# A second weight threshold moved midway into the last LayerNorm statistics, and its comparison, a diagonal and one more normalised tile given to GpSimd

## The chip, the cores and the metric

One core of a Trainium2 chip runs the whole program. The metric is the device time of one execution in microseconds, as the median of several runs. The engines are named as the profile names them: PE (TensorE matmul), PEld (its weight load), DVE (VectorE), ACT (ScalarE), POOL (GpSimd), SP (the queue that issues most transfers).

## What is computed

The input `x` holds 4 sequences of 1024 tokens of 128 columns. After a LayerNorm without weights, an attention branch and a feed-forward branch are added to it:

```python
xn = _layernorm(x)
# attention: folded LoRA weights, batch norm over all tokens, causal softmax, two projections
xa = einsum('btc,dc->btd', xn, W_attn + (A @ B)); xa = batchnorm(xa) * gamma + beta
att = softmax(causal(q @ k.T / sqrt(C))); y = (att @ v) @ W_proj.T @ (W_proj + pA @ pB).T
# feed-forward: both weights are ternary
def absmean(W):
    gamma = mean(abs(W)) + 1e-6
    return sign(W) * minimum(round(abs(W / gamma)), 1.0)      # -1, 0 or 1
h = gelu(xn @ absmean(W_fc).T); h = layernorm(h) * ln_w + ln_b   # 512 wide
out = x + y + h @ absmean(W_proj_ffn).T
```

A ternary weight is `(w > t) - (w < -t)` with the threshold `t = 0.5 * gamma`. The kernel makes it with two instructions: a comparison `below = w < -t`, and one that subtracts `below` from `w > t`.

## The kernel before

Tokens stand in 32 tiles of 128, in 8 groups of 4 (`GT`). Each engine has a list of instructions written out by hand; the order within an engine is the program's, and semaphores join the engines. There are two stages. In the first, all tiles are normalised and transposed, the weights are prepared and the first feed-forward tiles run. In the second, PE goes through a fixed stream of feed-forward units, query groups and attention units.

LayerNorm statistics come in six blocks (`LN_BLOCKS`): four of 4 tiles, and two, numbers 4 and 5, of 8 tiles. For each, DVE (`ln_block`, lines 604 to 621) runs one bn_stats and one bn_aggr per tile and then two small instructions, `ln_arg` (L618) and `ln_nmean` (L620). POOL (`ln_norm`, lines 323 to 338) waits for `ln_arg`, raises it to the power -0.5 (`ln_r`, L328), multiplies (`ln_nb`, L330), and then normalises those tiles of each group that ACT doesn't take (L337). How many ACT takes of each group's four is `ACT_TILES` (L437 on ACT). PE (`ln_products`, lines 838 to 850) waits for both, transposes the group and adds to a Gram matrix; ACT and DVE then take the transposed group from PSUM as a high half (`x_hi`, L442) and a low half (`x_low`, L588).

The weights: `threshold(k)` on DVE (L593 to L597) waits for a sum that PE makes (`thr_sum`; L895 and L900) and writes two one-column thresholds. `quantise(k)` (L601, L602) makes the ternary weight from them, k=0 for the first feed-forward weight, k=1 for the second. For the second, DVE also reduces `ln_w` to its maximum (L670), spreads it on a diagonal (`lnw_diag`, L673), PE sums it over the partitions (L904), and `lnw_scales` (L625 to L631) makes the scales `lnw_s` in four one-column instructions. POOL then multiplies the ternary weight by `lnw_s` into `w_ln` (L389), which stands in its order behind its first `split_low` (L358, a 128x1024 subtraction). PE sums `w_ln` (L915) ahead of `ln_products(7)`. Behind that stand, on ACT, `x_hi(7)`, gelu of tiles 6 and 7, `g_high(3)` (L459); on POOL, `split_low(3)`, `w_lo` (L382), the inverse deviations (L365 to L367), `split_low(4)` and a chain of small instructions for the batch norm (L394 to L403), on which ACT's scaled weights (L506) and PE's `folded_weights` wait.

In the kernel before, DVE does `ln_block(4)`, `threshold(0)`, `quantise(0)`, `x_low(2)`, `ln_block(5)`, the reduction, the diagonal, `threshold(1)`, `quantise(1)`, `prep_weights()`, `x_low(4)`, `f_stats(0)`, `lnw_scales()`, in this order (lines 664 to 679). POOL does `ln_norm(4)` and `ln_norm(5)` with nothing between them (lines 346 and 347).

Of the kernel before, what the change touches and what calls it, by code (L numbers as in the profile page):

```python
# [6 lines left out]
F32, F16, BF16, I32 = mybir.dt.float32, mybir.dt.float16, mybir.dt.bfloat16, mybir.dt.int32  # L7
ALU = mybir.AluOpType
ACT = mybir.ActivationFunctionType
AXX = mybir.AxisListType.X  # L10

P = 128
BATCH, T, C, R, H = 4, 1024, 128, 64, 512
TOKENS = BATCH * T
NT = TOKENS // P
GT = 4
NG = NT // GT
QT = T // P
HC = H // P
LN_EPS, BN_EPS, Q_EPS = 1e-5, 1e-5, 1e-6  # L20
# [32 lines left out]

LN_BLOCKS = [(0, 4), (4, 8), (8, 12), (12, 16), (16, 24), (24, 32)]
LN_BLOCK_OF = [next(i for i, (a, b) in enumerate(LN_BLOCKS) if a <= GT * g < b) for g in range(NG)]
ACT_TILES = [3, 3, 3, 3, 3, 2, 2, 2]
XN_SLOTS = 4
XT_BANKS = [5, 6]
UP_BANKS = 4
# [14 lines left out]
W_FC, W_PF, W_QKV, W_QKVT, W_O, W_OT, W_COLS = 0, 512, 1024, 1408, 1792, 1920, 2048  # L74
# [4 lines left out]
def block_kernel(nc, x_d, w_d, lora_d, out_d):  # L79
    x_v = x_d.rearrange("b (n p) c -> p (b n) c", p=P)  # L80
    out_v = out_d.rearrange("b (n p) c -> p (b n) c", p=P)
    with ExitStack() as ctx:
        def sb(name, shape, dt=F32):
            return ctx.enter_context(nc.sbuf_tensor(name, shape, dt))

        def sem(name):
            return ctx.enter_context(nc.semaphore(name))
# [3 lines left out]
        w_sb = sb("w_sb", [P, W_COLS + N_COLS])  # L91
        lora_sb = sb("lora_sb", [R, L_END])
        ident = sb("ident", [P, P])
# [214 lines left out]
        def _(pool):  # L308
# [14 lines left out]
            def ln_norm(k):  # L323

                first, end = LN_BLOCKS[k]
                block_tiles = slice(first, end)
                pool.wait_ge(ln_arg_done, k + 1)
                seq.link(nc.gpsimd.tensor_tensor(ln_r[:, block_tiles], ln_arg[:, block_tiles], neg_half[:, 0:end - first], ALU.pow))  # L328
                pool.wait_ge(ln_nmean_done, k + 1)
                nc.gpsimd.tensor_tensor(ln_nb[:, block_tiles], ln_nmean[:, block_tiles], ln_r[:, block_tiles],  # L330
                                        ALU.mult).then_inc(ln_nb_done, 1)
                pool.wait_ge(ln_nb_done, k + 1)
                for g in range(first // GT, end // GT):
                    wait(pool, gram_done, g + 1 - XN_SLOTS)
                    for t in range(ACT_TILES[g], GT):
                        n = GT * g + t
                        nc.gpsimd.tensor_scalar(xn_ring[:, g % XN_SLOTS, t, 0:C], x_sb[:, n, :], ln_r[:, n:n + 1],  # L337
                                                ln_nb[:, n:n + 1], ALU.mult, ALU.add).then_inc(xn_pool, 1)
# [5 lines left out]
            seq.settle()  # L344

            ln_norm(4)
            ln_norm(5)

            def split_low(k):
# [234 lines left out]
        def _(dve):  # L584
# [6 lines left out]
            def threshold(k):  # L591

                dve.wait_ge(thr_sum, k + 1)  # L593
                for part, sign in enumerate((1.0, -1.0)):
                    seq.mark(nc.vector.tensor_scalar(thr[:, 2 * k + part:2 * k + part + 1], banks[:, 3, 0:1],
                                                     sign * 0.5 / (H * C), sign * 0.5 * Q_EPS, ALU.mult, ALU.add))
                seq.settle()  # L597

            def quantise(k, src, dst):

                seq.link(nc.vector.tensor_scalar(below[:], src, thr[:, 2 * k + 1:2 * k + 2], None, ALU.is_lt))  # L601
                return nc.vector.scalar_tensor_tensor(dst, src, thr[:, 2 * k:2 * k + 1], below[:], ALU.is_gt, ALU.subtract)  # L602

            def ln_block(k, between=()):


                first, end = LN_BLOCKS[k]
                dve.wait_ge(x_in[k], 16)
                for n in range(first, end + 1):
                    if n < end:  # L610
                        seq.mark(nc.vector.bn_stats(ln_st[:, n, :], x_sb[:, n, :]))  # L611
                    if n > first:
                        seq.settle(1 if n < end else 0)
                        seq.mark(nc.vector.bn_aggr(ln_mv[:, n - 1, :], ln_st[:, n - 1, :]))
                for g in between:
                    x_low(g)
                seq.settle()
                nc.vector.tensor_scalar(ln_arg[:, first:end], ln_mv[:, first:end, 1], 1.0 / (XS * XS), LN_EPS / (XS * XS),  # L618
                                        ALU.mult, ALU.add).then_inc(ln_arg_done, 1)
                nc.vector.tensor_scalar(ln_nmean[:, first:end], ln_mv[:, first:end, 0], -1.0, None,  # L620
                                        ALU.mult).then_inc(ln_nmean_done, 1)

            def lnw_scales():

                dve.wait_ge(lnw_all, 1)  # L625
                seq.link(nc.vector.tensor_reduce(lnw_abs[:, 1:2], banks[:, 2, 0:P], axis=AXX, op=ALU.max))
                seq.link(nc.vector.tensor_scalar(ffn_scale[:, 0:1], lnw_abs[:, 1:2], 1.0 / ZS, 1e-30, ALU.mult, ALU.max))
                seq.link(nc.vector.reciprocal(ffn_scale[:, 1:2], ffn_scale[:, 0:1]))
                for c in range(HC):
                    last = nc.vector.tensor_scalar(lnw_s[:, c:c + 1], lnw_c[:, c:c + 1], ffn_scale[:, 1:2], None, ALU.mult)  # L630
                last.then_inc(lnw_done, 1)  # L631

            def f_stats(m):

# [18 lines left out]
            def prep_weights():  # L653
# [11 lines left out]
            threshold(0)  # L665
            quantise(0, w_sb[:, W_FC:W_FC + H], wq_fc[:]).then_inc(wq_fc_done, 1)
            x_low(2)
            ln_block(5, (3,))
            dve.wait_ge(w_in, 16)
            seq.link(nc.vector.tensor_reduce(lnw_abs[:, 0:1], lnw_c, axis=AXX, op=ALU.max,  # L670
                                             apply_absolute_value=True))
            dve.wait_ge(consts, 1)
            nc.vector.tensor_scalar(lnw_diag[:], ident[:], lnw_abs[:, 0:1], None, ALU.mult).then_inc(lnw_spread, 1)  # L673
            threshold(1)
            quantise(1, w_sb[:, W_PF:W_PF + H], wq_pf[:].rearrange("p k c -> p (k c)")).then_inc(wq_pf_done, 1)
            prep_weights()
            x_low(4)
# [462 lines left out]
```

## Time and profile before

| | |
|---|---|
| median of 3 runs | 135.98 us (135.89 to 136.25) |
| the profiled execution | 136.15 us |
| its span | 134.4 us |
| PE busy | 122.3 us (91%) |
| DVE busy | 109.1 us (81%) |
| ACT busy | 110.9 us (83%) |
| POOL busy | 108.3 us (81%) |
| granted clock of PE, mean | 0.998 |

The span runs from the first to the last instruction recorded; the execution's own time is 1.75 us longer. Busy shares are means over two stages with different limits, so the stage about the change has to be read by itself, by the timeline of each engine, what ended its idle time, and the chain of work that ended last. In a timeline a row has the start in us, the time in us, engine, line, operation, tiles, and in brackets the idle time just before it with what ended it. "x4" is a run of four that are shown as one.

### The profile page before, as it was taken

To read this page: it belongs to the slowest core of one execution; us is meant where nothing else is said; L and a number is where in the kernel's file an instruction comes from. 1 tells how busy PE (TensorE), PEld (TensorE's weight loads), DVE (VectorE), ACT (ScalarE), POOL (GpSimd) and SP (SyncE) were. 2 spreads that over 40 slices of the span, in tenths; PEclk is the share of its full clock that TensorE was granted. 3 is DMA by queue.
4 is the path that set the end of the run, shared out by engine and by line. 5 is a ranking of instruction groups with operands and counts; after the bars stand their busy time and mean duration, and the time that the engine had idled before them with its cause. 6 is when DMAs were issued, how large, how long until landed. Compare 5 with 4: busy or idle time off the path is not lost.

```text
span 134.4 us, 3844 instructions
## 1 busy us (share of the span) xinstructions
PE 122.3 (91%) x1377; PEld 98.4 (73%) x1377; DVE 109.1 (81%) x370; ACT 110.9 (83%) x182; POOL 108.3 (81%) x104
## 2 busy tenths in 40 slices
PE   5978878999885899999999999999999999999980
PEld 5967666778475687777768877886787877888970
DVE  0698999999694779998997696895995998797970
ACT  4069899999995789999959989999979979999700
POOL 4188559999999999999998999887989989888000
PEclk9999999999999999999999999999999999999999
DMA  4999003579997599999999998999999999999955
GB/s 129 251 308 312 0 0 63 98 138 178 142 194 139 113 135 225 182 136 215 184 148 205 190 124 163 190 123 196 193 154 121 259 184 202 195 155 191 248 151 157
DMA packets 76386, 22.47 MB, mean 167 GB/s; under 512 B 67856, under 2 KB 76048, under 8 KB 76368
## 3 DMA queue, kind: packets, MB, share of 16 engines
q1 hardware_dynamic: 75616, 21.71, 91.1%
q10 hardware_dynamic: 752, 0.52, 1.4%
q8 instruction: 11, 0.18, 0.5%
q14 instruction: 7, 0.06, 0.2%
HBM read 3.35 MB, written 2.10 MB: 41 GB/s over the span
## 4 chain that ended last, share of the span: by engine, by line
PE 63%; POOL 12%; DVE 10%; issue 5%; ACT 4%; DMA 3%; POOLq 0%; ACTq 0%
PE banks L1045 6%; PE banks L1035 6%; PE banks L1009 6%; PE banks L1011 6%; PE banks L1010 6%; PE banks L1036 6%; PE banks L928 4%; PE banks L933 4%; PE banks L929 4%; POOL e_split L358 3%; DMA x_sb<-x_dram 3%; DVE ln_st L611 3%; PE banks L877 2%; PE banks L878 2%; POOL ln_r L328 2%
## 5 line engine op out<-in xcount | busy, mean ns | idle before, releaser
L358 POOL TENSOR_TENSOR e_split<-e,e_split 128x1024 f16<-128x1024 f32 x33 | 70.0, 2133 | 6.0 <-ACT e L537 5.6
L755 DVE TENSOR_REDUCE nmax<-banks 128x1 f32<-128x1024 f32 (+7 forms) x32 | 22.9, 750 | 7.9 <-PE banks L1012 7.9
L537 ACT ACTIVATE e_split<-banks,nbias,amax 128x1024 f16<-128x1024 f32 (+7 forms) x32 | 25.4, 842 | 4.6 <-DVE nbias L759 4.4
L537 ACT ACTIVATE e<-banks,nbias,amax 128x1024 f32<-128x1024 f32 (+7 forms) x32 | 25.5, 849 | 0.0
L638 DVE BATCH_NORM_STATS2 fst<-e 128x6 f32<-128x512 f32 x32 | 20.4, 679 | 1.8 <-ACT e L451 1.8
L1035 PE MATMUL banks<-u_hi,eT 128*128 128x129 f16 x144 | 19.6, 220 | 0.0
L1036 PE MATMUL banks<-u_lo,eT 128*128 128x128 f16 x144 | 19.6, 219 | 0.0
L451 ACT ACTIVATE e<-banks 128x512 f32<-128x512 f32 x32 | 17.3, 596 | 0.7 <-PE banks L878 0.7
L459 ACT ACTIVATE e_split<-e 128x1024 f16<-128x1024 f32 x16 | 17.0, 1061 | 0.4
L928 PE MATMUL banks<-w_hi,eT 128*128 128x128 f16 x112 | 15.5, 219 | 1.0 <-DVE x_sb L650 1.0
L1010 PE MATMUL banks<-xT_lo,qT_hi 128*128 128x512 f16 (+3 forms) x48 | 15.6, 326 | 0.0
L1009 PE MATMUL banks<-xT_hi,qT_hi 128*128 128x512 f16 (+3 forms) x48 | 15.6, 325 | 0.0
L929 PE MATMUL banks<-w_lo,eT 128*128 128x128 f16 x112 | 15.5, 219 | 0.0
L1011 PE MATMUL banks<-xT_hi,qT_lo 128*128 128x512 f16 (+3 forms) x48 | 15.4, 326 | 0.0
L1035 PEld LDWEIGHTS banks<-u_hi,eT 128*128 128x128 f16 x144 | 14.1, 98 | 0.8
L1036 PEld LDWEIGHTS banks<-u_lo,eT 128*128 128x128 f16 x144 | 14.0, 98 | 0.0
L437 ACT ACTIVATE xn_ring<-x_sb,ln_nb,ln_r 128x128 f32<-128x128 f32 x21 | 9.0, 489 | 5.9 <-POOL ln_nb L330 5.8
L1045 PE MATMUL banks<-u_hi,eT 128*128 128x129 f16 x144 | 13.4, 220 | 0.0
L928 PEld LDWEIGHTS banks<-w_hi,eT 128*128 128x128 f16 x112 | 10.9, 98 | 3.0 <-DVE x_sb L650 2.0
L328 POOL TENSOR_TENSOR ln_r<-ln_arg,neg_half 128x4 f32<-128x4 f32 (+1 forms) x6 | 7.3, 1221 | 6.9 <-DVE ln_arg L618 5.5
L877 PE MATMUL banks<-wq_fc,xT_hi 128*128 128x512 f16 x32 | 12.2, 380 | 0.3 <-ACT e L451 0.3
L878 PE MATMUL banks<-wq_fc,xT_lo 128*128 128x512 f16 x32 | 12.1, 379 | 0.0
(169 smaller groups left out, 308.5 us busy)
## 6 DMA issues: line engine op xcount, KB each, us to landing
x_sb<-x_dram SPq DMA_DIRECT2D x4, 256.0 KB, 4.8
x_sb<-x_dram SPq DMA_DIRECT2D x2, 512.0 KB, 7.1
eT<-e_split SPq DMA_TRANSPOSE x64, 3.3
out_dram<-x_sb SPq DMA_DIRECT2D x4, 256.0 KB, 3.3
w_sb<-w_dram SPq DMA_DIRECT2D x1, 775.0 KB, 7.9
out_dram<-x_sb SPq DMA_DIRECT2D x1, 512.0 KB, 3.5
w_sb<-w_dram SPq DMA_DIRECT2D x1, 256.0 KB, 5.5
out_dram<-x_sb ACTq DMA_DIRECT2D x1, 256.0 KB, 3.0
```

Of the source, the lines that this page charges most:

```text
L358: nc.gpsimd.tensor_tensor(e_split[:, buf, 1, 0:width(k)], e32[:, buf, 0:width(k)], e_split[:, buf, 0, 0:width(k)], ALU.subtract).then_inc( ...
L537: last = nc.scalar.activation(to[:, P * first:P * (first + i + 1)], scores_of(a, first, i + 1), ACT.Exp, bias=nbias[:, a % S_BUFS, s:s + 1 ...
L638: nc.vector.bn_stats(fst[:, n, :], e32[:, m % E_BUFS, H * t:H * (t + 1)]).then_inc(fst_done, 1)
L755: seq.mark(nc.vector.tensor_reduce(nmax[:, k % S_BUFS, s:s + 1], scores_of(k, first, i + 1), axis=AXX, op=ALU.max, negate=True))
L928: mm(to, eT[:, buf, 0, HC * t + c, :], w_hi[:, c, :], start=(c == 0), stop=False)
L929: mm(to, eT[:, buf, 0, HC * t + c, :], w_lo[:, c, :], start=False, stop=False)
L1009: mm(to, qT_hi[:, query], xT_hi[:, keys], start=opens, stop=False, skip_group_check=True)
L1010: mm(to, qT_hi[:, query], xT_lo[:, keys], start=False, stop=False, skip_group_check=True)
L1011: mm(to, qT_lo[:, query], xT_hi[:, keys], start=False, stop=hi < end, skip_group_check=True)
L1035: mm(to, eT[:, buf, 0, first + j, :], u_hi[:, n, 0:SUM_COL], start=(j == 0), stop=False)
L1036: mm(to[:, 0:C], eT[:, buf, 0, first + j, :], u_lo[:, n, :], start=False, stop=False)
L1045: last = mm(to, eT[:, buf, 1, first + j, :], u_hi[:, n, 0:SUM_COL], start=False, stop=(j == i))
```

## The change

1. `ACT_TILES` gives group 4 two tiles on ACT and two on POOL, where it was three and one.
2. The reduction of `ln_w` to its maximum stands on DVE ahead of `ln_block(5)`, with a semaphore of its own.
3. `threshold(1)` stands inside `ln_block(5)`, ahead of the statistics of its fifth tile.
4. The diagonal and the comparison of the second weight (`below_pf`, a new tile) are POOL's, between `ln_norm(4)` and `ln_norm(5)`. DVE's `quantise(1)` waits for the comparison.
5. The thresholds have a semaphore `thr_done` in place of DVE's own counter.
6. The four one-column instructions for `lnw_s` are one of four columns.

```diff
-ACT_TILES = [3, 3, 3, 3, 3, 2, 2, 2]
+ACT_TILES = [3, 3, 3, 3, 2, 2, 2, 2]
@@ POOL
             ln_norm(4)
+            pool.wait_ge(lnw_max, 1)
+            nc.gpsimd.tensor_scalar(lnw_diag[:], ident[:], lnw_abs[:, 0:1], None, ALU.mult).then_inc(lnw_spread, 1)
+            pool.wait_ge(thr_done, 4)
+            nc.gpsimd.tensor_scalar(below_pf[:], w_sb[:, W_PF:W_PF + H], thr[:, 3:4], None, ALU.is_lt).then_inc(below_done, 1)
             ln_norm(5)
@@ DVE, threshold(k) and quantise(k)
-                    seq.mark(nc.vector.tensor_scalar(thr[:, 2 * k + part:2 * k + part + 1], banks[:, 3, 0:1],
-                                                     sign * 0.5 / (H * C), sign * 0.5 * Q_EPS, ALU.mult, ALU.add))
-                seq.settle()
+                    nc.vector.tensor_scalar(thr[:, 2 * k + part:2 * k + part + 1], banks[:, 3, 0:1],
+                                            sign * 0.5 / (H * C), sign * 0.5 * Q_EPS, ALU.mult, ALU.add).then_inc(thr_done, 1)
-                seq.link(nc.vector.tensor_scalar(below[:], src, thr[:, 2 * k + 1:2 * k + 2], None, ALU.is_lt))
-                return nc.vector.scalar_tensor_tensor(dst, src, thr[:, 2 * k:2 * k + 1], below[:], ALU.is_gt, ALU.subtract)
+                dve.wait_ge(thr_done, 2 * (k + 1))
+                if k == 0:
+                    seq.link(nc.vector.tensor_scalar(below[:], src, thr[:, 1:2], None, ALU.is_lt))
+                else:
+                    dve.wait_ge(below_done, 1)
+                return nc.vector.scalar_tensor_tensor(dst, src, thr[:, 2 * k:2 * k + 1], (below, below_pf)[k][:], ALU.is_gt, ALU.subtract)
@@ DVE, ln_block(k, between, midway) and lnw_scales
                 for n in range(first, end + 1):
+                    if n == first + GT:
+                        midway()
-                for c in range(HC):
-                    last = nc.vector.tensor_scalar(lnw_s[:, c:c + 1], lnw_c[:, c:c + 1], ffn_scale[:, 1:2], None, ALU.mult)
-                last.then_inc(lnw_done, 1)
+                nc.vector.tensor_scalar(lnw_s[:], lnw_c, ffn_scale[:, 1:2], None, ALU.mult).then_inc(lnw_done, 1)
@@ DVE, order
             x_low(2)
-            ln_block(5, (3,))
             dve.wait_ge(w_in, 16)
-            seq.link(nc.vector.tensor_reduce(lnw_abs[:, 0:1], lnw_c, axis=AXX, op=ALU.max,
-                                             apply_absolute_value=True))
-            dve.wait_ge(consts, 1)
-            nc.vector.tensor_scalar(lnw_diag[:], ident[:], lnw_abs[:, 0:1], None, ALU.mult).then_inc(lnw_spread, 1)
-            threshold(1)
+            nc.vector.tensor_reduce(lnw_abs[:, 0:1], lnw_c, axis=AXX, op=ALU.max, apply_absolute_value=True).then_inc(lnw_max, 1)
+            ln_block(5, (3,), midway=lambda: threshold(1))
+            dve.wait_ge(w_in, 16)
             quantise(1, w_sb[:, W_PF:W_PF + H], wq_pf[:].rearrange("p k c -> p (k c)")).then_inc(wq_pf_done, 1)
```

## Rows read from the trace of the kernel before

**Rows 1.** The page's chain that ended last, shares of the span by engine
```profile
PE 63%; POOL 12%; DVE 10%; issue 5%; ACT 4%; DMA 3%; POOLq 0%; ACTq 0%
```

**Rows 2.** Windows by stage: stretch, length, busy (x) of PE, PEld, DVE, ACT, POOL
```profile
31.10:46.10 15.00, 12.22 (x135) 9.16 (x133) 11.99 (x43) 12.54 (x21) 14.24 (x18) 1.00 0.93 150
46.10:134.40 88.30, 84.35 (x1074) 67.66 (x1074) 71.69 (x211) 74.69 (x112) 71.98 (x46) 1.00 1.05 178
```

**Rows 3.** The chain that ended last, in order of time: start, us, what
```profile
19.76 0.04 POOL ln_r L328
...
25.57 1.05 POOL w_ln L389
...
26.66 1.16 PE banks L915 x8
...
28.29 0.60 ACT xT_hi L442
...
31.05 0.49 POOL e_split L358
```

**Rows 4.** Timeline of POOL about the last two blocks
```profile
16.84 1.30 POOL L337 TENSOR_SCALAR xn_ring<-x_sb,ln_r,ln_nb 128x128 f32<-128x128 f32 x3
19.76 1.64 POOL L328 TENSOR_TENSOR ln_r<-ln_arg,neg_half 128x8 f32<-128x8 f32 x1 [1.61 <-DVE ln_arg L618]
...
21.78 1.73 POOL L337 TENSOR_SCALAR xn_ring<-x_sb,ln_r,ln_nb 128x128 f32<-128x128 f32 x4
23.48 2.13 POOL L358 TENSOR_TENSOR e_split<-e,e_split 128x1024 f16<-128x1024 f32 x1
```

**Rows 5.** Timeline of DVE about the last block and the second weight
```profile
17.68 0.26 DVE L611 BATCH_NORM_STATS2 ln_st<-x_sb 128x6 f32<-128x128 f32 x1
...
19.51 0.16 DVE L618 TENSOR_SCALAR ln_arg<-ln_mv 128x8 f32<-128x8 f32 x1
19.58 0.17 DVE L620 TENSOR_SCALAR ln_nmean<-ln_mv 128x8 f32<-128x8 f32 x1
19.66 0.15 DVE L670 TENSOR_REDUCE lnw_abs<-w_sb 128x1 f32<-128x4 f32 x1
...
20.04 0.22 DVE L595 TENSOR_SCALAR thr<-banks 128x1 f32<-128x1 f32 x2
20.29 0.49 DVE L601 TENSOR_SCALAR below<-w_sb,thr 128x512 f16<-128x512 f32 x1
20.81 0.75 DVE L602 SCALAR_TENSOR_TENSOR wq_pf<-w_sb,thr,below 128x512 f16<-128x512 f32 x1
...
24.83 0.58 DVE L630 TENSOR_SCALAR lnw_s<-w_sb,ffn_scale 128x1 f32<-128x1 f32 x4
```

**Rows 6.** Timeline of PE: the sum for the second threshold
```profile
17.10 0.28 PE L900 MATMUL banks<-wabs,ones 128*128 128x1 f32 x2
```

**Rows 7.** Groups of POOL by line and shape: busy us, mean ns, idle before
```profile
L373 POOL TENSOR_TENSOR x_sb<-x_sb,bias 128x512 f32<-128x512 f32 x8 | 10.2, 1270 | 0.0
...
L337 POOL TENSOR_SCALAR xn_ring<-x_sb,ln_r,ln_nb 128x128 f32<-128x128 f32 x11 | 4.8, 447 | 0.6
...
L367 POOL TENSOR_SCALAR f_rs<-f_r,ffn_scale 128x8 f32<-128x8 f32 x4 | 1.3, 313 | 0.4
```

**Rows 8.** Timeline of ACT: group 4, and the last transposed group
```profile
16.77 1.26 ACT L437 ACTIVATE xn_ring<-x_sb,ln_nb,ln_r 128x128 f32<-128x128 f32 x3 [0.58 <-POOL ln_nb L330]
...
28.29 0.60 ACT L442 ACTIVATE xT_hi<-banks 128x512 f16<-128x512 f32 x1 [0.24 <-PE banks L845]
```

**Rows 9.** The tile e_last: ns min/median/max of its two writes
```profile
L781 DVE TENSOR_TENSOR e_last<-e,e_split x2: 680/926/1172, 123.7 to 124.8; 128x512 f16<-128x512 f32 x2
```

**Rows 10.** Timelines of POOL and DVE where both read SBUF
```profile
14.82 1.64 POOL L328 TENSOR_TENSOR ln_r<-ln_arg,neg_half 128x8 f32<-128x8 f32 x1 [1.39 <-DVE ln_nmean L620]
...
15.42 0.75 DVE L602 SCALAR_TENSOR_TENSOR wq_fc<-w_sb,thr,below 128x512 f16<-128x512 f32 x1
...
122.23 2.13 POOL L358 TENSOR_TENSOR e_split<-e,e_split 128x1024 f16<-128x1024 f32 x1 [0.56 <-ACT e L537]
```

More of the change, by code:

```diff
@@ L113, in block_kernel @@
         below = sb("below", [P, H], F16)
+        below_pf = sb("below_pf", [P, H], F16)
         wq_fc = sb("wq_fc", [P, H], F16)
@@ L173, in block_kernel @@
         wq_fc_done, wq_pf_done = sem("wq_fc_done"), sem("wq_pf_done")
+        thr_done, below_done = sem("thr_done"), sem("below_done")
         ln_nmean_done = sem("ln_nmean_done")
@@ L179, in block_kernel @@
         wm_done, pf32_done = sem("wm_done"), sem("pf32_done")
+        lnw_max = sem("lnw_max")
         lnw_spread, lnw_all, lnw_done = sem("lnw_spread"), sem("lnw_all"), sem("lnw_done")
@@ L594, in threshold, with ln_block @@
                 for part, sign in enumerate((1.0, -1.0)):
-                    seq.mark(nc.vector.tensor_scalar(thr[:, 2 * k + part:2 * k + part + 1], banks[:, 3, 0:1],
-                                                     sign * 0.5 / (H * C), sign * 0.5 * Q_EPS, ALU.mult, ALU.add))
-                seq.settle()
+                    nc.vector.tensor_scalar(thr[:, 2 * k + part:2 * k + part + 1], banks[:, 3, 0:1],
+                                            sign * 0.5 / (H * C), sign * 0.5 * Q_EPS, ALU.mult, ALU.add).then_inc(thr_done, 1)
             def quantise(k, src, dst):
-                seq.link(nc.vector.tensor_scalar(below[:], src, thr[:, 2 * k + 1:2 * k + 2], None, ALU.is_lt))
-                return nc.vector.scalar_tensor_tensor(dst, src, thr[:, 2 * k:2 * k + 1], below[:], ALU.is_gt, ALU.subtract)
-            def ln_block(k, between=()):
+                dve.wait_ge(thr_done, 2 * (k + 1))
[4 more added lines that the diff above has]
+                return nc.vector.scalar_tensor_tensor(dst, src, thr[:, 2 * k:2 * k + 1], (below, below_pf)[k][:], ALU.is_gt, ALU.subtract)
+            def ln_block(k, between=(), midway=lambda: None):
                 first, end = LN_BLOCKS[k]
```

## The prediction

> **What bounds the kernel now.** I read the chain that ended last first. PE carries 63% of it, but POOL carries 12% and DVE 10% [rows 1], so there is more than one limit. The windows by stage show where. From 46.1 us on, PE is busy for 84.35 of 88.30 us: there PE's own work is the bound, in a fixed order. From 31.1 to 46.1 us POOL is busy for 14.24 of 15.00 us and PE only for 12.22 [rows 2]. The change edits the stretch from 16.7 to 26 us, so the question is how a shift made there reaches 46.1 us, and the chain in order of time answers it. POOL's `ln_r` of the last block starts at 19.76 us. On POOL there follow, without a gap, `ln_nb`, four normalised tiles, the first split and `w_ln` at 25.57. PE's sums of `w_ln` start at 26.66, the last group's transposes stand behind them, ACT's copy of that group starts at 28.29, and through two gelus and a split POOL is released at 31.05 [rows 3]. From there POOL runs in one piece to the batch norm's small instructions, on which ACT and PE wait; after that PE is the bound. So the start of `ln_r` at 19.76 decides. The timeline of POOL says what set it: POOL had been idle for 1.61 us, until DVE's `ln_arg` [rows 4].
>
> **What the change adds ahead of that point.** There are two conditions for `ln_r(5)` now, and the later one counts.
>
> DVE: the reduction and the two thresholds of the second weight move from behind `ln_arg` to ahead of it. Small instructions on DVE follow one another at 0.07 to 0.08 us (19.51, 19.58, 19.66), though each lasts 0.15 to 0.17 [rows 5]. So the reduction costs 0.08 and the two thresholds 0.14, as their pair lasts 0.22, one of 0.15 and one pitch of 0.07 [rows 5]. Sum 0.22. Bounds: 0 if they slip into gaps between statistics, and 0.45 if none of the three overlaps its neighbour (3 x 0.15). The rows of the same engine at the same place carry the pitch, so I take 0.22. Is there a wait in it? The fifth tile's statistics start at 17.68 [rows 5], some 17.8 after the reduction; PE's sum runs from 17.10 to 17.38 [rows 6]. Margin 0.4 us, no wait; if it were late, each 0.1 us would go to `ln_arg` in full. `ln_arg` gets to 19.73, and `ln_r`, which starts 0.25 behind it today (19.76 less 19.51), could start at 19.98.
>
> POOL: the fourth tile, the diagonal and the comparison go into the idle 1.61 us. Four tiles take 1.70 us from start to start (21.78 to 23.48 [rows 4]), 0.425 each; from 16.84 they end at 18.54. The diagonal is a tensor_scalar of the same shape as a tile: 0.42, so 18.96. For the comparison (tensor_scalar, 128x512, one scalar from a tile, f16 out) POOL has no row. Nearest: 8 columns take 0.313 and 128 columns 0.447 [rows 7], which is 1.1 ns a column; 384 more columns make 0.447 + 0.43 = 0.88. Bounds: about 0.49, if POOL were as quick as DVE's own comparison at 20.29 [rows 5], and 1.79, four times the 128-column row. The two-input 128x512 takes 1.27 [rows 7] and should be dearer than one input. I take 0.88: POOL is free at 19.8, before DVE's 19.98, and `ln_r` starts at 19.98, **0.22 us later than today**. With 1.04 both would be level; with more, POOL's own work is the later.
>
> **What it takes away, and where that goes.** DVE: the diagonal, the thresholds, the reduction and the comparison go from between `ln_nmean` and `quantise(1)`. Its second instruction starts now at about 19.9 in place of 20.81, 0.9 sooner. One instruction in place of four saves about 3 x 0.14 = 0.4 more (four last 0.58 together, one 0.15, so (0.58 - 0.15) / 3 is the pitch [rows 5]). DVE reaches the end of `lnw_scales` over 1.2 us earlier. But today it is done at 24.83 + 0.58 = 25.41, and POOL starts `w_ln` at 25.57, straight behind its split (23.48 + 2.13 = 25.61 [rows 4]): POOL's own order was last, not DVE. This gain is worth nothing on the path.
>
> ACT: one tile less of group 4 is worth about 0.4 us (three take 1.26 [rows 8]). ACT then keeps this lead to `x_hi(7)`, where it is idle for 0.24 us today, waiting for PE's transposes, which stand behind the sums of `w_ln` [rows 3, 8]. Its idle time grows to 0.24 + 0.4 + 0.22 = 0.86; nothing comes of it. Group 4 needs POOL's second tile, done by 16.84 + 2 x 0.43 = 17.7, and ACT's second, at the same time, where ACT's third is done at 18.0 today: PE starts the group some 0.3 earlier, which is no loss.
>
> PE: the diagonal is there at 19.0; today DVE can't begin it before 19.8 (19.66 + 0.15 [rows 5]), so PE's sum over it never waits longer than now. If POOL were late with it, the cover is that 0.8 us and DVE's time for it. No transfer is moved or added, and SP's queue is as it was. Behind POOL's new waits (the maximum, from 16.9, and the thresholds, from 18.0) only `ln_norm(5)` is queued, and both are met before POOL arrives there. Behind DVE's new wait for the comparison stand `prep_weights`, `x_low(4)` and the first statistics, all with 0.9 us more room than today.
>
> **The sum.** +0.22 on `ln_r(5)`, handed on link by link: `w_ln` 25.79, PE's sums 26.88, `x_hi(7)` 28.51, `split_low(3)` 31.27 (POOL would be free at about 25.79 + 1.05 + 2 x 2.1 = 31.0, so it follows ACT as today), batch norm, PE's stage. Profiled execution 136.15 + 0.22 = 136.37; it stands 0.17 above the median of the runs, so the median goes from 135.98 to 136.20 us. A measurement of this kernel tells about 0.3% (0.41 us) from no change.
>
> **Rivals.**
>
> (a) **DVE's second instruction and `ln_r` collide.** Both read SBUF, and by the times above DVE's `quantise(1)` starts at about 19.9 and POOL's `ln_r` at 19.98, just behind. What can that cost? The two writes of `e_last` are the same instruction with two SBUF inputs: one takes 680 ns and one 1172; the first starts at 123.7, the second 1.1 later, so the first is the slow one [rows 9], and it starts within POOL's split of 122.23 to 124.36 [rows 10]. So two readers of SBUF on DVE and POOL can hold each other up by 0.49 us. Against it: `wq_fc` ran in 0.75 us at 15.42 in the middle of POOL's `ln_r` of 14.82 to 16.46 [rows 10], as long as `wq_pf` took. But there POOL came first; here DVE does. If `ln_r` waits for the end of DVE's 0.75 us, it starts at about 20.6, and the total is 0.22 + 0.62 = 0.84: **136.8 us, slower**. It decides as soon as the comparison ends before `ln_arg` plus 0.25 (a comparison under 0.97 us).
> The Trainium skill, page "SBUF — State Buffer", section "Who interferes with whom", has this as a rule: a VectorE instruction with two SBUF inputs and a GpSimd instruction that reads SBUF share a port, and whichever starts first holds it to its end. By that rule, the trace agrees on `e_last` (0.49 us) and disagrees on `wq_fc`, which wasn't held up.
>
> (b) **The comparison is slow on POOL.** From 1.24 us on, the shift passes 0.41 us; at 1.27 it is 0.45, at the bound of 1.79 POOL is free at 20.75 and the shift is 0.97: 136.4 to **136.95 us, slower**. For it: POOL's power of 8 columns takes 1.64 us [rows 4], so its time depends on the operation. Against: its multiplications stand at about 1 ns a column.
>
> (c) **The relief of DVE and ACT reaches the end.** If `x_hi(7)` followed ACT's order and not PE's, the 0.4 would come back: 135.98 - 0.4 = **135.6 us**, and with DVE's lead below that. Against it stands every idle row above: ACT waited 0.24 us at `x_hi(7)`, POOL 1.61 at `ln_r`.
>
> (d) The change does not do what it says, as the moved instructions vanish into gaps of DVE: shift 0, 136.0 us. It goes with the forecast's class.
>
> **Chances.** Forecast (shift of 0.1 to 0.4, (d) with it): 0.46. (a): 0.28. (b): 0.16. (c): 0.10. So faster by over 0.3% 0.10, within 0.3% 0.46, slower by over 0.3% 0.44. The forecast's own range is 136.0 to 136.4 us. The range for 8 in 10 takes in (a) and (b) almost to its bound, and leaves most of (c) out: 135.8 to 136.9 us.
>
> **What would show it.** Right: `ln_r` of the last block starts at 19.9 to 20.1 us, DVE's `ln_arg` at 19.7, `wq_pf` near 19.9, `w_ln` at 25.8 behind a POOL with no gap, `x_hi(7)` at 28.5 with over 0.7 us of idle time before it. (a) shows as an `ln_r` of about 2.3 us or one that starts 0.6 behind its release. (b) shows as the comparison's own duration and no idle time ahead of `ln_r`. Wrong altogether would be a `w_ln` at 25.6 or sooner, or an end of the span that doesn't follow it.

## The result, and the profile after

The changed kernel takes 137.28 us (median of 10 runs, 136.69 to 138.29) against 136.05 us of the kernel before (10 runs). The ratio is 1.0102, 95% interval 1.008 to 1.0124: slower by 1.1 to 1.7 us, where +0.2 was forecast with a range up to 136.9. All ratios here are of the fast executions alone (without one of 137.56 us of the kernel before), so this one is not quite that of the two medians, 1.0090. The profiled execution took 137.41 us with a span of 135.6.

The timeline of POOL in the changed kernel, about the last two blocks, answers to [rows 4]:

```profile
16.61 1.74 POOL L340 TENSOR_SCALAR xn_ring<-x_sb,ln_r,ln_nb 128x128 f32<-128x128 f32 x4
18.32 0.61 POOL L352 TENSOR_SCALAR lnw_diag<-ident,lnw_abs 128x128 f32<-128x128 f32 x1
18.92 1.57 POOL L354 TENSOR_SCALAR below_pf<-w_sb,thr 128x512 f16<-128x512 f32 x1
20.45 1.66 POOL L331 TENSOR_TENSOR ln_r<-ln_arg,neg_half 128x8 f32<-128x8 f32 x1
...
22.51 1.73 POOL L340 TENSOR_SCALAR xn_ring<-x_sb,ln_r,ln_nb 128x128 f32<-128x128 f32 x4
24.20 2.13 POOL L367 TENSOR_TENSOR e_split<-e,e_split 128x1024 f16<-128x1024 f32 x1
26.50 1.04 POOL L398 TENSOR_TENSOR w_ln<-wq_pf,lnw_s 128x512 f32<-128x512 f16 x1 [0.17 <-DVE lnw_s L643]
```

The idle 1.61 us ahead of `ln_r` is gone. It holds the diagonal (0.61 us, I had 0.42) and the comparison (1.57 us, I had 0.88); `ln_r` starts straight behind them and no longer behind `ln_arg`. Further down there is a new idle time that the prediction excluded: `w_ln` waits 0.17 us for DVE's `lnw_s`. The timeline of DVE in the changed kernel, against [rows 5], says why:

```profile
17.68 0.19 DVE L604 TENSOR_SCALAR thr<-banks 128x1 f32<-128x1 f32 x2
...
19.64 0.16 DVE L632 TENSOR_SCALAR ln_arg<-ln_mv 128x8 f32<-128x8 f32 x1
19.71 0.17 DVE L634 TENSOR_SCALAR ln_nmean<-ln_mv 128x8 f32<-128x8 f32 x1
20.63 0.75 DVE L614 SCALAR_TENSOR_TENSOR wq_pf<-w_sb,thr,below_pf 128x512 f16<-128x512 f32 x1 [0.75 <-POOL below_pf L354]
...
24.65 1.71 DVE L643 TENSOR_SCALAR lnw_s<-w_sb,ffn_scale 128x4 f32<-128x4 f32 x1
```

The one instruction of four columns lasts 1.71 us, where four of one column lasted 0.58 together. It ends at 26.36, as POOL's split ends (24.20 + 2.13 = 26.33). And `wq_pf` starts at 20.63, 0.18 earlier than before and not 0.9, as it had to wait 0.75 us for POOL's comparison. The timeline of ACT in the changed kernel, at its tiles of the last block and at the last transposed group, against [rows 8]:

```profile
22.43 0.88 ACT L446 ACTIVATE xn_ring<-x_sb,ln_nb,ln_r 128x128 f32<-128x128 f32 x2 [0.40 <-POOL ln_nb L333]
...
29.22 0.60 ACT L451 ACTIVATE xT_hi<-banks 128x512 f16<-128x512 f32 x1 [1.27 <-PE banks L854]
```

At the last group it waited 1.27 us, 1.03 more than before. The lead that ACT got by its missing tile came to nothing, as forecast, but not here: it was gone at 22.43, where ACT waited 0.40 us for POOL's late `ln_nb`. The kernel before has no idle time there, and ACT starts these tiles 7.07 us behind the start of `wq_fc` (22.43 less 15.36) as against 7.09 (22.51 less 15.42). The 1.03 at the last group is the lateness of PE's group alone, where the prediction had the lead in it. The last stage by windows, in the changed kernel (columns as in [rows 2]):

```profile
46.10:135.60 89.50, 85.19 (x1077) 67.75 (x1075) 72.57 (x215) 75.48 (x113) 73.02 (x47) 1.00 1.05 178
```

PE is busy for 85.19 of 89.50 us: still the bound. From PE's sum over `m_diag` at its head to the span's end it is 88.4 us in the changed kernel (47.17 to 135.6) and 88.3 before (46.13 to 134.4), and 88.2 to 88.5 in every kernel of the table below. So what a kernel gains or loses is made before that point.

**One clock for all traces.** When the first stage gets going differs by up to 0.9 us between traces of nearly the same program (`wq_fc` on DVE starts between 14.50 and 15.42 us). So I count from that start. POOL's place against it isn't fixed: `ln_r` of block 4 starts 0.60 us ahead of it before and in e1_columns, and 0.77 ahead in the changed kernel's trace (14.59 and 15.36), so an `ln_r` that POOL's own work sets is 0.17 earlier there than it would be. Each number is one start less another from the timelines of the run; the last column is its ratio of times to the kernel before:

| run | ln_arg | ln_r | w_ln | PE's sum over m_diag | ratio (95%) |
|---|---|---|---|---|---|
| before | 4.09 | 4.34 | 10.15 | 30.71 | |
| changed | 4.28 | 5.09 | 11.14 | 31.81 | 1.0102 (1.0080 to 1.0124) |
| e1_columns | 4.29 | 5.26 | 11.10 | 31.76 | 1.0067 (1.0045 to 1.0089) |
| e2_compare | 4.28 | 4.52 | 10.80 | 31.38 | 1.0039 (1.0019 to 1.0058) |
| e3_both | 4.29 | 4.53 | 10.60 | 31.16 | 1.0015 (0.9996 to 1.0033) |
| e4_one | 4.09 | 4.33 | 10.38 | 30.96 | 1.0010 (0.9991 to 1.0028) |
| e9_two_op | 4.28 | 5.50 | 11.35 | 32.16 | 1.0083 (1.0058 to 1.0109) |
| e12_prep_first | 4.28 | 4.52 | 10.36 | 30.94 | 1.0011 (0.9994 to 1.0028) |
| e10_tiles | 4.08 | 4.33 | 9.74 | 30.31 | 0.9968 (0.9951 to 0.9984) |
| e11_tiles | 4.09 | 4.34 | 9.30 | 30.65 | 1.0005 (0.9986 to 1.0024) |
| e14_low_only | 3.63 | 3.88 | 10.28 | 30.84 | 1.0007 (0.9987 to 1.0028) |
| e13_low_late | 3.63 | 3.88 | 9.82 | 30.40 | 0.9996 (0.9978 to 1.0013) |
| e15_clear | 3.63 | 3.88 | 9.84 | 30.40 | 0.9997 (0.9971 to 1.0023) |

In the changed kernel `w_ln` is 0.99 us late: 0.75 at `ln_r`, the rest between `ln_r` and `w_ln`. PE's sum is 1.10 late, and the runs say 1.1 to 1.7. The 0.11 between them stays unexplained; in e9_two_op it is 0.25, in e1_columns 0.10, and at most 0.02 in the runs where `w_ln` is less late.

### The profile page after: what moved, and what is told of

It is laid out like the page before. It is cut to its first block, busy times and chain, and to the rows that moved or that the text cites. A ratio compares the mean times of both kernels' runs of the same rounds, so it can differ in the third digit from the quotient of the medians.

```text
span 135.6 us, 3841 instructions
## 1 busy us (share of the span) xinstructions
PE 122.8 (91%) x1377; PEld 99.3 (73%) x1377; DVE 109.5 (81%) x365; ACT 110.6 (82%) x181; POOL 110.9 (82%) x107
## 4 chain that ended last, share of the span: by engine, by line
PE 63%; POOL 13%; DVE 11%; ACT 4%; issue 3%; DMA 3%; POOLq 0%; DVEq 0%; ACTq 0%
PE banks L1054 6%; PE banks L1044 6%; PE banks L1018 6%; PE banks L1020 6%; PE banks L1045 6%; PE banks L1019 6%; PE banks L937 4%; PE banks L942 4%; PE banks L938 4%; POOL ln_r L331 3%; DMA x_sb<-x_dram 3%; POOL e_split L367 2%; PE banks L887 2%; PE banks L886 2%; DVE fst L650 2%
## 5 line engine op out<-in xcount | busy, mean ns | idle before, releaser
L367 POOL TENSOR_TENSOR e_split<-e,e_split 128x1024 f16<-128x1024 f32 x33 | 70.0, 2131 | 6.1 <-ACT e L546 5.6
L446 ACT ACTIVATE xn_ring<-x_sb,ln_nb,ln_r 128x128 f32<-128x128 f32 x20 | 8.5, 485 | 6.0 <-POOL ln_nb L333 6.0
L662 DVE SCALAR_TENSOR_TENSOR x_sb<-banks,f_rs,x_sb 128x128 f32<-128x128 f32 x32 | 9.6, 341 | 3.0 <-POOL f_rs L376 3.0
```

Source lines behind the costliest of these rows:

```text
L367: nc.gpsimd.tensor_tensor(e_split[:, buf, 1, 0:width(k)], e32[:, buf, 0:width(k)], e_split[:, buf, 0, 0:width(k)], ALU.subtract).then_inc( ...
```

## The experiments

**What the new instructions cost alone (e5_bench).** The kernel before with a tail of single instructions behind all its work. Each waits for the one before; only for the overlaps does one engine start just behind the other:

```diff
+            seq.link(nc.gpsimd.tensor_scalar(b_o16[:, 0:H], src, ptr, None, ALU.is_lt))
...
+            seq.link(nc.gpsimd.tensor_scalar(b_o16[:, 0:H], src, ptr, None, ALU.mult))
...
+            seq.link(nc.gpsimd.tensor_scalar(b_o32[:, 0:H], src, ptr, neg_half[:, 1:2], ALU.mult, ALU.add))
...
+            for i in range(4):
+                nc.gpsimd.memset(b_o32[:, H + i:H + i + 1], 0.0).then_inc(b_pool, 1)
+                seq.link(nc.gpsimd.tensor_tensor(b_o16[:], b_in[:], b_in16[:], ALU.subtract))
+                pool.wait_ge(b_dve, i + 2)
+            seq.link(nc.gpsimd.tensor_tensor(b_o32[:, 0:8], b_in[:, 0:8], neg_half[:], ALU.pow))
...
+            dve.wait_ge(b_pool, 1)
+            seq.link(nc.vector.tensor_scalar(b_out[:, 16:20], lnw_c, sc, None, ALU.mult))
...
```

> The kernel before, with a tail of instructions that measure costs by themselves; the tail lengthens the span, so only durations count. On POOL alone: comparison 128x512 to f16 (as in the change), to f32, multiplication 128x512 to f16 and f32, multiply-and-add with two scalars, comparison with an immediate, and 128x128 with one and with two operations. Theory: the comparison's 1.57 us in the changed kernel is its own cost, so it takes 1.5 to 1.6 alone, and a single multiplication of 128x128 about 0.6 where multiply-and-add takes 0.45. Rival: DVE's statistics beside it slow it; then it takes about 0.9 alone and 1.5 only in the last step, beside six statistics. On DVE: one instruction of 4 columns, of 1, of 3, and a two-input 128x512, each first with POOL idle and then just behind the start of a POOL subtraction 128x1024 (2.1 us). Theory: POOL holds up the 4 columns until its subtraction ends (2 us in place of 0.2), and the two-input one, but not 1 or 3 columns. Rival: the 4 columns are slow alone too (over 1 us), or 1 column is held up as well. Last, a power of 8 columns on POOL just behind the start of a two-input DVE instruction: 1.65 us if rival (a) of the prediction has no basis, 2.2 or more, or a later start, if it has.

The timeline of POOL in e5_bench, in its tail (L429 comparison to f16, L431 and L432 one multiplication to f16 and to f32, L433 multiply and add, L435 and L436 the same two of 128 columns, L439 the subtraction, L441 the power, L444 the comparison beside statistics):

```profile
132.48 1.58 POOL L429 TENSOR_SCALAR b_o<-b_in,neg_half 128x512 f16<-128x512 f32 x1 [6.19 <-DVE b_out L871]
...
135.81 1.58 POOL L431 TENSOR_SCALAR b_o<-b_in,neg_half 128x512 f16<-128x512 f32 x1
137.48 1.57 POOL L432 TENSOR_SCALAR b_o<-b_in,neg_half 128x512 f32<-128x512 f32 x1
139.16 0.76 POOL L433 TENSOR_SCALAR b_o<-b_in,neg_half 128x512 f32<-128x512 f32 x1
...
141.59 0.61 POOL L435 TENSOR_SCALAR b_o<-b_in,neg_half 128x128 f32<-128x128 f32 x1
142.31 0.44 POOL L436 TENSOR_SCALAR b_o<-b_in,neg_half 128x128 f32<-128x128 f32 x1
...
142.86 2.12 POOL L439 TENSOR_TENSOR b_o<-b_in 128x1024 f16<-128x1024 f32 x1
...
153.29 2.04 POOL L441 TENSOR_TENSOR b_o<-b_in,neg_half 128x8 f32<-128x8 f32 x1 [0.94 <-DVE b_out L883]
...
155.84 1.57 POOL L444 TENSOR_SCALAR b_o<-b_in,neg_half 128x512 f16<-128x512 f32 x1 [0.35 <-DVE b_out L886]
```

The comparison takes 1.58 us alone and 1.57 beside DVE's statistics: it is its own cost. A single multiplication of the same shape costs as much, 1.58 to f16 and 1.57 to f32, and multiply-and-add to f32, which does more, 0.76. My extrapolation started from the normalised tile, which is a multiply-and-add: the rows of 128 columns show the pair, 0.44 and 0.61, and the changed kernel's diagonal is the 0.61. The timeline of DVE in the same tail (L867 4 columns, L870 two inputs, both with POOL idle; L873 4 columns, L876 1 column, L879 3 columns, L882 two inputs, each inside POOL's subtraction):

```profile
130.50 0.23 DVE L867 TENSOR_SCALAR b_out<-w_sb,ffn_scale 128x4 f32<-128x4 f32 x1
...
131.28 0.75 DVE L870 SCALAR_TENSOR_TENSOR b_f<-b_in,ffn_scale,below 128x512 f16<-128x512 f32 x1
...
142.94 2.07 DVE L873 TENSOR_SCALAR b_out<-w_sb,ffn_scale 128x4 f32<-128x4 f32 x1 [10.66 <-POOL b_o L438]
...
145.51 0.21 DVE L876 TENSOR_SCALAR b_out<-w_sb,ffn_scale 128x1 f32<-128x1 f32 x1 [0.25 <-POOL b_o L438]
...
147.75 2.06 DVE L879 TENSOR_SCALAR b_out<-w_sb,ffn_scale 128x3 f32<-128x3 f32 x1 [1.77 <-POOL b_o L438]
...
150.31 2.59 DVE L882 SCALAR_TENSOR_TENSOR b_f<-b_in,ffn_scale,below 128x512 f16<-128x512 f32 x1 [0.25 <-POOL b_o L438]
...
153.06 0.74 DVE L884 SCALAR_TENSOR_TENSOR b_f<-b_in,ffn_scale,below 128x512 f16<-128x512 f32 x1
```

Four columns take 0.23 us alone and 2.07 inside the subtraction (142.86 to 144.98; the instruction ends at 145.01). One column is free of it, 0.21. Three columns are held as well, 2.06: there my expectation was wrong. The two-input instruction goes from 0.75 to 2.59. The other way round, POOL's power behind a two-input instruction of 153.06 took 2.04 in place of 1.64: rival (a) has a basis.

The Trainium skill, page "SBUF — State Buffer", section "Who interferes with whom", names as holders of the port that VectorE and GpSimd share not only instructions with two SBUF inputs but also a `tensor_scalar` that runs in a two-port mode. The Trainium skill's page "VectorE: DVE Perf Modes", section "What auto-detection actually checks", gives that mode to a single source and a destination in SBUF whose outermost non-unit dimensions are both even, or equal. By that rule four columns (even) and three (equal in source and destination) are held; one column has no such dimension, which I read as not held. The trace agrees, with 2.07, 2.06 and 0.21 us.

**Each of the two costs undone in the changed kernel.**

```diff
 e1_columns: one instruction for lnw_s -> four of one column again
-                nc.vector.tensor_scalar(lnw_s[:], lnw_c, ffn_scale[:, 1:2], None, ALU.mult).then_inc(lnw_done, 1)
+                for c in range(HC):
+                    last = nc.vector.tensor_scalar(lnw_s[:, c:c + 1], lnw_c[:, c:c + 1], ffn_scale[:, 1:2], None, ALU.mult)
+                last.then_inc(lnw_done, 1)
 e2_compare: the comparison on DVE again, the rest as changed
-            pool.wait_ge(thr_done, 4)
-            nc.gpsimd.tensor_scalar(below_pf[:], w_sb[:, W_PF:W_PF + H], thr[:, 3:4], None, ALU.is_lt).then_inc(below_done, 1)
...
-                    dve.wait_ge(below_done, 1)
+                    seq.link(nc.vector.tensor_scalar(below_pf[:], src, thr[:, 3:4], None, ALU.is_lt))
 e3_both: both
```

> The changed kernel with four one-column instructions for lnw_s again. Theory (POOL's split held the 4-column instruction for 1.5 us, and w_ln waited 0.2 us for it): lnw_s takes 0.58 for its four, w_ln starts straight behind the split, and the time is 0.2 us below the changed kernel's, about 1.1 us above the kernel before (ratio 1.008). Rival (the whole loss is the comparison on POOL): the time is the changed kernel's, ratio 1.010.

> The changed kernel with the second comparison back on DVE, in the same place of its order; diagonal, extra tile, early threshold and the 4-column instruction stay. Theory: ln_r of the last block starts 0.25 us behind ln_arg again, 0.7 us earlier than in the changed kernel; the 4-column instruction is still held up to the end of the split and w_ln waits 0.2 for it: 0.4 us above the kernel before, ratio 1.003. Rival (the early thresholds and reduction on DVE cost most): still 0.9 us or more above, ratio 1.007.

> Both undone: comparison on DVE and four one-column instructions; what stays is the early reduction and threshold, the diagonal on POOL and the extra tile there. Theory: only the 0.2 us of small DVE instructions ahead of ln_arg are left, 0.2 us above the kernel before, ratio 1.0015. Rival (the lead of DVE and ACT is worth something): at or below the kernel before, ratio 1.000 or less.

The ratios, 1.0067, 1.0039 and 1.0015, are near what was expected of the theory. The timeline of POOL, then that of DVE in e1_columns:

```profile
26.19 1.04 POOL L398 TENSOR_TENSOR w_ln<-wq_pf,lnw_s 128x512 f32<-128x512 f16 x1
```

```profile
24.55 0.57 DVE L644 TENSOR_SCALAR lnw_s<-w_sb,ffn_scale 128x1 f32<-128x1 f32 x4
```

With the columns undone, `w_ln` follows the split without idle time and comes 5.84 us behind `ln_r` (11.10 less 5.26) as against 6.05 in the changed kernel: 0.21 for the columns. The ratio falls by more, 0.0035 or 0.5 us, but the two intervals leave room for 0.2. With the comparison undone, `ln_r` is 0.57 earlier, at 4.52. But e3_both is 0.45 late at `w_ln` and not 0.2. The timeline of POOL in e3_both, then that of DVE:

```profile
19.03 1.90 POOL L331 TENSOR_TENSOR ln_r<-ln_arg,neg_half 128x8 f32<-128x8 f32 x1 [0.79 <-DVE ln_arg L630]
```

```profile
18.93 0.48 DVE L611 TENSOR_SCALAR below_pf<-w_sb,thr 128x512 f16<-128x512 f32 x1
```

`ln_r` lasts 1.90 us in place of 1.64. DVE's 128x512 comparison started 0.1 us ahead of it, right behind `ln_nmean`, where before it came 0.5 us behind `ln_r`. In e2_compare it is the same: the comparison starts at 19.73, `ln_r` at 19.83, and that `ln_r` lasts 1.89. Whether the comparison is what holds `ln_r` up was tested by putting two instructions that read PSUM ahead of it:

```diff
 e12_prep_first: e3_both, and
             dve.wait_ge(w_in, 16)
+            prep_weights()
             quantise(1, w_sb[:, W_PF:W_PF + H], wq_pf[:].rearrange("p k c -> p (k c)")).then_inc(wq_pf_done, 1)
-            prep_weights()
```

> The run with comparison and one-column instructions undone (e3_both), with one more edit: DVE does prep_weights (inputs in PSUM) between ln_nmean and quantise(1), so that its 128x512 comparison no longer starts just ahead of POOL's ln_r. In e3_both that ln_r took 1.90 us. Theory (the comparison on DVE, then the two-input instruction, hold the port against an ln_r that starts behind them): ln_r takes 1.64 again, w_ln comes 0.25 us earlier, 0.2 us above the kernel before, ratio 1.0010 or less. Rival (ln_r was longer for something else, such as the diagonal ahead of it): 1.90 as in e3_both.

```profile
19.75 1.66 POOL L331 TENSOR_TENSOR ln_r<-ln_arg,neg_half 128x8 f32<-128x8 f32 x1 [0.95 <-DVE ln_arg L630]
```

The timeline of POOL in e12_prep_first has `ln_r` at 1.66 us, and `w_ln` is at 10.36: 0.21 behind the kernel before, of which `ln_arg` is 0.19. So three of the change's costs are separated at `w_ln`: 0.19 for the instructions ahead of `ln_arg`, 0.21 for the four columns, and the rest of the 0.99, 0.59, for the comparison, as the diagonal and the extra tile stand on POOL in e12_prep_first too. The times can't tell e12_prep_first from e3_both (1.0011 and 1.0015); the durations do.

**The four columns in the kernel before (e4_one).** The edit of `lnw_s` alone:

```diff
-                for c in range(HC):
-                    last = nc.vector.tensor_scalar(lnw_s[:, c:c + 1], lnw_c[:, c:c + 1], ffn_scale[:, 1:2], None, ALU.mult)
-                last.then_inc(lnw_done, 1)
+                nc.vector.tensor_scalar(lnw_s[:], lnw_c, ffn_scale[:, 1:2], None, ALU.mult).then_inc(lnw_done, 1)
```

> The kernel before with one edit: one 4-column instruction for lnw_s. Theory: it starts at 24.8 us, inside POOL's first split (23.5 to 25.6), and is held to the split's end, 0.8 us in place of 0.2; w_ln then waits for it instead of following the split, as it did in the changed kernel: 0.2 us above the kernel before, ratio 1.0015. Rival (one instruction for four saves 0.4 us on DVE, as the prediction had it): it lasts 0.2, w_ln starts straight behind the split, ratio 1.000.

The timeline of DVE, then that of POOL in e4_one:

```profile
24.48 0.82 DVE L629 TENSOR_SCALAR lnw_s<-w_sb,ffn_scale 128x4 f32<-128x4 f32 x1
```

```profile
23.14 2.13 POOL L358 TENSOR_TENSOR e_split<-e,e_split 128x1024 f16<-128x1024 f32 x1
25.45 1.04 POOL L389 TENSOR_TENSOR w_ln<-wq_pf,lnw_s 128x512 f32<-128x512 f16 x1 [0.17 <-DVE lnw_s L629]
```

The instruction lasts 0.82 us, until the split's end (23.14 + 2.13 = 25.27; 24.48 + 0.82 = 25.30), and there is 0.17 us of idle time at `w_ln`, which comes 0.23 later. At `w_ln` one instruction for four loses; in time (1.0010) it is too small to be told from nothing.

**A second operation for POOL's two instructions (e9_two_op).** The changed kernel with the one-column `lnw_s`, and

```diff
-            nc.gpsimd.tensor_scalar(lnw_diag[:], ident[:], lnw_abs[:, 0:1], None, ALU.mult)
+            nc.gpsimd.tensor_scalar(lnw_diag[:], ident[:], lnw_abs[:, 0:1], 0.0, ALU.mult, ALU.add)
-            nc.gpsimd.tensor_scalar(below_pf[:], w_sb[:, W_PF:W_PF + H], thr[:, 3:4], None, ALU.is_lt)
+            nc.gpsimd.tensor_scalar(below_pf[:], w_sb[:, W_PF:W_PF + H], thr[:, 3:4], 1.0, ALU.is_lt, ALU.mult)
```

> The changed kernel with four one-column instructions, and POOL's comparison and diagonal each given a second operation that changes nothing (times 1.0, plus 0.0), as the measured costs alone say that two operations take half the time of one. Theory: comparison 0.76 us and diagonal 0.44, POOL free before ln_arg is there; then DVE's two-input instruction for wq_pf starts 0.1 us ahead of ln_r and holds it up by 0.4 to 0.6 (ln_r of 2.0 to 2.3 us in place of 1.64): 0.6 to 0.8 us above the kernel before, ratio 1.005. Rival (no hold-up): ln_r of 1.64, only the 0.2 of DVE's added instructions: ratio 1.0015. Rival 2 (a comparison is slow with two operations as well): comparison 1.5, ratio as without this edit, 1.0067.

The timeline of POOL in e9_two_op:

```profile
17.82 0.37 POOL L352 TENSOR_SCALAR lnw_diag<-ident,lnw_abs 128x128 f32<-128x128 f32 x1
18.28 2.02 POOL L354 TENSOR_SCALAR below_pf<-w_sb,thr 128x512 f16<-128x512 f32 x1
```

The theory that I had drawn from e5_bench was wrong: multiply-and-add makes the diagonal quick (0.37), but compare-and-multiply makes the comparison dearer, 2.02 us. What is quick on POOL is that pair of operations, not two operations as such; why was not tried. The ratio is 1.0083. And since `ln_r` again started behind POOL's own work, rival (a) could not show in this run.

**Using the idle time for what is cheap there (e10_tiles, e11_tiles).** On the kernel before, with nothing added ahead of `ln_arg`:

```diff
-ACT_TILES = [3, 3, 3, 3, 3, 2, 2, 2]
+ACT_TILES = [3, 3, 3, 3, 2, 1, 3, 2]      # e10_tiles
+ACT_TILES = [3, 3, 3, 3, 1, 1, 3, 3]      # e11_tiles
-            f_stats(0)
             lnw_scales()
+            f_stats(0)
```

> The kernel before with two edits that use what was seen: POOL takes the extra normalised tiles of groups 4 and 5 in its idle 1.6 us and one tile less behind ln_r of the last block (ACT_TILES 3,3,3,3,2,1,3,2), and DVE makes lnw_s ahead of the first feed-forward statistics, so that w_ln isn't left waiting for it. Nothing is added ahead of ln_arg. Theory (the path is POOL's order from ln_r to w_ln): w_ln 0.43 us earlier, and so is everything behind it: 0.4 us below the kernel before, ratio 0.997. Rival (ACT's order is the bound at the last transposed group): 0.2 us or less, ratio 0.9985 or more.

> As the one before, with three tiles of groups 4 and 5 each on POOL and one of groups 6 and 7 each (ACT_TILES 3,3,3,3,1,1,3,3). Theory: POOL's order behind ln_r loses two tiles, 0.85 us; then PE's order ahead of the sums of w_ln is last, and w_ln's sums start 0.6 us earlier: 0.6 us below the kernel before, ratio 0.9955. Rival (ACT becomes the bound at the last transposed group): 0.4 us below or less, ratio 0.997 or more.

The timeline of POOL in e10_tiles:

```profile
16.37 2.18 POOL L337 TENSOR_SCALAR xn_ring<-x_sb,ln_r,ln_nb 128x128 f32<-128x128 f32 x5
19.42 1.64 POOL L328 TENSOR_TENSOR ln_r<-ln_arg,neg_half 128x8 f32<-128x8 f32 x1 [0.87 <-DVE ln_arg L618]
...
21.44 1.32 POOL L337 TENSOR_SCALAR xn_ring<-x_sb,ln_r,ln_nb 128x128 f32<-128x128 f32 x3
...
24.83 1.04 POOL L389 TENSOR_TENSOR w_ln<-wq_pf,lnw_s 128x512 f32<-128x512 f16 x1
```

Five tiles instead of three go into the idle time, of which 0.87 us is left, and three instead of four stand behind `ln_r`. `w_ln` is 0.41 earlier, PE's sum 0.40, and the ratio is 0.9968 (0.9951 to 0.9984): faster than both kernels. The two edits weren't run apart, but the tiles alone couldn't have given this: in the kernel before `lnw_s` is done 9.99 us behind the start of `wq_fc` (25.41 less 15.42), and `w_ln`, which needs it, now starts at 9.74. e11_tiles gets `w_ln` 0.85 earlier but PE's sum only 0.06: that is the rival, ACT's order. The timeline of ACT in e11_tiles:

```profile
18.42 0.60 ACT L442 ACTIVATE xT_hi<-banks 128x512 f16<-128x512 f32 x1 [0.69 <-PE banks L845]
```

ACT waits 0.69 us for the transposed group 4. POOL's third tile of it ends at about 17.6 (six take 2.62 us from 16.33), and PE starts the group at 17.75, 0.4 later than in e10_tiles (17.35). From there to the last transposed group ACT has no idle time: it is the bound there.

**Moving ln_arg the other way (e14_low_only, e13_low_late, e15_clear).** e14_low_only is the kernel before, e13_low_late is e10_tiles, with

```diff
-                for g in between:
-                    x_low(g)
                 seq.settle()
...
+                for g in between:
+                    x_low(g)
```

> The kernel before with that edit alone. Theory: 0.5 us below the kernel before, ratio 0.9963; it is the change's own point, ln_arg, moved the other way. Rival (another engine is just behind POOL on this path): 0.2 us or less, ratio 0.9985 or more.

> e10_tiles with one more edit: the x_low of the two last blocks stands behind ln_nmean and no longer between the statistics and ln_arg, where it takes DVE 0.57 us each. Theory (ln_arg of the last block starts the path, and nothing waits for that x_low): ln_arg and ln_r 0.5 us earlier, on top of the 0.4 of e10_tiles: 0.9 us below the kernel before, ratio 0.9935. Rival (ACT, which is busy without a gap up to the last transposed group, takes over as the bound): no more than 0.6 below, ratio 0.9955.

`ln_arg` comes 0.46 and 0.45 earlier, and nothing of it arrives: the ratios are 1.0007 and 0.9996, and `w_ln` is 0.13 and 0.08 later than without this edit. Between `ln_r` and `w_ln` there are 6.40 us in e14_low_only in place of 5.81, and 5.94 in e13_low_late in place of e10_tiles' 5.41. The timeline of POOL, then that of DVE in e13_low_late:

```profile
20.73 0.73 POOL L330 TENSOR_TENSOR ln_nb<-ln_nmean,ln_r 128x8 f32<-128x8 f32 x1
```

```profile
20.65 0.75 DVE L602 SCALAR_TENSOR_TENSOR wq_pf<-w_sb,thr,below 128x512 f16<-128x512 f32 x1
```

`ln_nb`, an instruction of 8 columns, takes 0.73 us in place of 0.20 and ends at 21.46, where DVE's two-input instruction ends (21.40). Before, that instruction started while POOL was inside `ln_r` (20.81, with `ln_r` from 19.76 to 21.40) and cost nothing; with `ln_r` earlier, POOL comes out of it too soon. e15_clear is e13_low_late with

```diff
             threshold(1)
+            prep_weights()
             quantise(1, w_sb[:, W_PF:W_PF + H], wq_pf[:].rearrange("p k c -> p (k c)")).then_inc(wq_pf_done, 1)
-            prep_weights()
```

> e13_low_late with one more edit: DVE does prep_weights before quantise(1), so that its two-input instruction for wq_pf starts 0.7 us later, behind POOL's ln_nb. In e13_low_late ln_nb took 0.73 us in place of 0.20 and ended with that instruction. Theory (the port was held): ln_nb takes 0.2 to 0.3, w_ln comes 0.4 to 0.5 us earlier than in e13_low_late, and the time is 0.7 us or more below the kernel before, ratio 0.9945. Rival (POOL's normalised tiles then hold the two-input instruction in turn, and w_ln waits for DVE): ln_nb 0.2, but w_ln behind an idle time that ends with lnw_s, ratio 0.9965 or more.

The timeline of POOL, then that of DVE in e15_clear:

```profile
20.19 0.20 POOL L330 TENSOR_TENSOR ln_nb<-ln_nmean,ln_r 128x8 f32<-128x8 f32 x1
20.49 1.87 POOL L337 TENSOR_SCALAR xn_ring<-x_sb,ln_r,ln_nb 128x128 f32<-128x128 f32 x3
```

```profile
20.79 0.82 DVE L602 SCALAR_TENSOR_TENSOR wq_pf<-w_sb,thr,below 128x512 f16<-128x512 f32 x1
```

`ln_nb` has its 0.20 again, but three tiles now take 1.87 us, where e10_tiles has 1.32. The hold-up of 0.55 us only moved to the POOL instructions beside which DVE's now runs, which neither side expected, and `w_ln`, at 9.84, is no earlier than in e13_low_late. One thing stays open: by PE's sum both runs should be 0.31 us below the kernel before (a ratio of 0.9977), and the intervals of their ratios, 0.9978 to 1.0013 and 0.9971 to 1.0023, have that at their edge or just outside.

## Why the prediction was wrong

- **The bound and the path: right.** The start of `ln_r` in the last block and POOL's order behind it set when PE's stage begins, and that stage is 88.2 to 88.5 us long whatever stands before. The relief of ACT and of DVE's list reached nothing (rival (c)). But ACT's lead did not last until `x_hi(7)` as I wrote; it ended in 0.40 us of idle time at ACT's tiles of the last block.
- **DVE ahead of `ln_arg`: right.** 0.22 forecast, 0.19 measured (4.28 less 4.09); the wait for the threshold's sum was never open, as the pair starts at 17.68 straight behind the statistics.
- **POOL's time in its idle gap: the step that failed first.** I took "8 columns 0.313, 128 columns 0.447, so 512 make 0.88". The slope joined two kinds of instruction: the 8 columns (L367) are one multiplication, the 128 (L337) multiply and add. Between like and like, 0.313 at 8 columns and the 0.61 of one multiplication at 128, it is 2.5 ns a column, which makes 0.61 + 384 x 2.5 ns = 1.56 at 512. Measured 1.57; the diagonal, which I had priced by a normalised tile too, 0.61 in place of 0.42. Then POOL and not DVE sets `ln_r`, 0.75 later than before. That is rival (b), which had 0.16; by its own arithmetic 1.57 makes 18.96 + 1.57 = 20.53, so +0.77 (the 0.19 that the diagonal adds and the 0.17 by which POOL ran ahead in that trace about cancel). (The text of (b) has 0.97 for its bound, where 20.75 less 19.76 is 0.99.) With 0.77 on the median it would have made 136.75 us; the 137.28 measured needs the next step too. I gave it too little, although the two bounds that I wrote down, 0.49 and 1.79, were far apart.
- **The four columns as one: the step that failed next.** "Saves about 0.4, worth nothing on the path" priced an instruction by its own duration, and left out what runs beside it on POOL. It lasts 1.71, DVE is done at 26.36 in place of 25.41, not 1.2 earlier but 0.95 later, and `w_ln` waits: another 0.21. No rival had it, though the held-up `e_last` stood in [rows 9].
- **Rival (a), the collision:** it did not happen in the changed kernel, as the comparison ended too late for it. But one starting just ahead does hold the other up: the power by 0.40 us in e5_bench and by 0.26 in e3_both (there by the comparison), `ln_nb` by 0.53 in e13_low_late. Its price of 0.62 was somewhat high.
- **The sum:** 0.19 + 0.56 at `ln_r`, + 0.24 to `w_ln` (0.21 of it the columns) = 0.99 there, 1.10 at PE's sum (the last 0.11 unexplained), where 0.22 was forecast. The runs' median rose by 1.23. The difference lies within the interval of the ratio; a part of it may be the 0.17 that the profiled execution was spared, which no run shows.

## What to carry to other kernels

Price an instruction on GpSimd by a row with the same operations, not only the same shape: one operation took 1.58 us where multiply-and-add took 0.76. Before merging small VectorE instructions, or moving one, look at what GpSimd runs at that moment: beside a GpSimd subtraction, a `tensor_scalar` of three or four columns and an instruction with two SBUF inputs waited until it had ended, and one that came first held the GpSimd instruction behind it. An engine's idle gap ahead of a wait is worth filling with work taken from behind that wait (here one tile, 0.4 us), and with nothing that lengthens what the wait is for.

## What the runs showed of the hardware that I had not expected

- POOL, tensor_scalar 128x512: 1.56 to 1.58 us with one operation and a scalar from a tile, comparison or multiplication, f16 or f32 out; 1.49 for a comparison with a constant; 0.76 with multiply and add; 2.02 with compare and multiply by a constant.
- DVE, tensor_scalar of 3 or 4 columns: 0.23 us alone, 2.06 to 2.07 inside a POOL subtraction of 2.12 us; of 1 column: 0.21 in both. The two-input instruction of 128x512: 0.75 alone, 2.59 there.
- A power on POOL holds nothing for most of its 1.64 us: DVE's comparison and two-input instruction ran in 0.49 and 0.75 us inside it in the kernel before. But it is itself held if such an instruction starts just ahead of it: 1.89, 1.90 and 2.04 us.
